# Row maxima over two PSUM banks at a time in a fused attention and mixture-of-experts block

## Chip, cores and metric

One core of a Trainium2 chip runs the whole block. The metric is the device time of one execution in microseconds (us). TensorE is named PE here (PEld for its weight loads), VectorE is DVE, ScalarE is ACT, GpSimd is POOL and SyncE is SP.

## What is computed

Four sequences of 1024 tokens with 256 channels go through attention (16 heads of 16 channels, rotary position encoding), a residual layer norm, a mixture of 16 experts with two picks a token and a shared expert, and a second layer norm. What matters here is the softmax in attention:

```python
att = jnp.einsum('bhqd,bhkd->bhqk', q, k) * scale
att = jax.nn.softmax(att, axis=-1)
out = jnp.einsum('bhqk,bhkd->bhqd', att, v)
```

The softmax needs the maximum of each row of 1024 keys.

## The kernel before

Attention runs as 16 units, each one sequence and four heads (`UNITS`, `HG`). A unit has 16 steps (`STEPS`): two halves of 512 queries by eight key tiles of 128. In one step PE makes, for each of the four heads, a scores matmul (keys on the partitions, 512 queries as columns) into one of the `scores_ps` banks; ACT takes the exponential from there into `probs`. At the end of the step PE multiplies the `probs` of the step before by the values (`values`, eight matmul records into `acc_ps`).

The maxima are computed ahead of the scores, 12 steps earlier (`LEAD`), from a second product with the queries on the partitions and the keys as columns (`rowmax_scores`). One query tile and one head take two matmuls of 512 keys, `kh` 0 and 1, each into one `rowmax_ps` bank. DVE reduces each bank to one negated maximum for each partition (`take_maxima`, L497). `split_maxima` takes the smaller of the two (L503), splits it into two bf16 parts (L508, L510), PE turns them (`turn_negmax`), DVE copies them (`copy_negmax`) and two DMAs place them as two more rows under the queries (`place_negmax`), so that the scores matmul subtracts the maximum.

PSUM has eight banks of 512 floats: three for `scores_ps`, three for `rowmax_ps` (both counted by `BANKS`), one for `acc_ps`, one for `misc_ps`, which holds projections and transposes.

Every engine runs its instructions in the order written. PE's order in a step is fixed by the loop in `unit`: scores 0, maxima 0, scores 1, maxima 1, scores 2, maxima 2, scores 3, maxima 3, then the values. I write S0 to S3 and M0 to M3 for these matmuls, V for the values, E0 to E3 for the four exponentials. A scores matmul waits until the exponential that read its bank `BANKS` matmuls ago is done (L328); a maxima matmul waits in the same way for the reduction (L315). Between V and the next S0 some steps hold one more piece of work: two steps of a unit a projection (`project_qk`), two a transpose of the output (`turn_out`), two a transpose of the maxima. Behind the exponentials of some steps ACT copies the accumulator (`copy_acc`, twice in a unit) or projected data; between its reductions DVE shuffles (`swap`), splits the maxima and normalises.

The first unit is preceded by an opening (`unit` with `this` false): there PE runs 12 steps of maxima with no scores, and one piece of the value projection for the other sequences in each (`project_v`, which borrows the `scores_ps` banks). The last unit has maxima in its first four steps alone. Units are emitted in a loop over pairs; the step with key tile 3 is the first of a loop pass.

Of the kernel before, what the change touches and what calls it, by code (L numbers as in the profile page):

```python
# [6 lines left out]
P = 128  # L7
B, L, D, HEADS, HD = 4, 1024, 256, 16, 16
# [4 lines left out]
HG = 4  # L13
# [2 lines left out]
KT = L // P  # L16
HALF = 512
STEPS = KT * (L // HALF)
BANKS = 3
CHUNKS = KT // 2  # L20
EXP_COUNT = 2

# [6 lines left out]
ROWS = SLOTS * HD  # L29
# [13 lines left out]
ALU = mybir.AluOpType  # L43
ACT = mybir.ActivationFunctionType
AX = mybir.AxisListType
# [15 lines left out]
def attention(nc, x_t, w_units, cos_t, sin_t, eye, parts_dram, attn, load_weights):  # L61
# [5 lines left out]
    with ExitStack() as ctx:  # L67
        def sb(name, shape, dt=F32):
            return ctx.enter_context(nc.sbuf_tensor(name, shape, dt))

        def ps(name, shape, dt=F32):
            return ctx.enter_context(nc.psum_tensor(name, shape, dt))
# [3 lines left out]


        scores_ps = [ps(f"scores_ps{n}", [P, HALF]) for n in range(BANKS)]
        rowmax_ps = [ps(f"rowmax_ps{n}", [P, HALF]) for n in range(BANKS)]
        acc_ps = ps("acc_ps", [P, HALF])  # L80
        misc_ps = ps("misc_ps", [P, HALF])
        misc_bf = misc_ps[:, :].bitcast(BF16)
# [18 lines left out]
        q_st = [sb(f"q_st{p}", [ROWS + M_ROWS, 2, HG, HALF], BF16) for p in range(2)]  # L101
        k_st = [sb(f"k_st{p}", [ROWS + M_ROWS, HG, L], BF16) for p in range(2)]
        probs = [sb(f"probs{p}", [P, HG, HALF]) for p in range(2)]
        early_x = [probs[p][:, :, :].rearrange("p g n -> p (g n)").rearrange("p (c t) -> p c t", c=2) for p in range(2)]
        halfmax = sb("halfmax", [P, 4, HG, 2])
        negmax = sb("negmax", [P, HG, 4])
        negmax_parts = sb("negmax_parts", [P, M_ROWS, HG, 4], BF16)
        negmax_t = sb("negmax_t", [M_ROWS * HG * 4, P], BF16)
        acc_sb = sb("acc_sb", [P, HALF])
# [27 lines left out]
        rowmax_ready = sem("rowmax_ready")  # L137
        rowmax_read = sem("rowmax_read")
        negmax_step = sem("negmax_step")
        negmax_ready = sem("negmax_ready")  # L140
# [127 lines left out]
        def _(pe):  # L268
# [37 lines left out]
            def rowmax_scores(v, par, m, n, first=False):  # L306

                if m == 0 and n == 0:
                    pe.wait_ge(k_loaded, (v + 1) * (SLOTS * 16))
                    pe.wait_ge(q_loaded, (v + 1) * (SLOTS * 16))  # L310
                r = 4 * m + n
                qt, g, kh = r // 8, r % 8 // 2, r % 2
                if not (first and r < BANKS):

                    pe.wait_ge(rowmax_read, v * (4 * STEPS) + max(0, r - (BANKS - 1)))  # L315
                nc.tensor.matmul(rowmax_ps[r % BANKS][:, :], q_st[par][0:ROWS, qt // 4, g, qt % 4 * P:(qt % 4 + 1) * P],  # L316
                                 k_st[par][0:ROWS, g, kh * HALF:(kh + 1) * HALF], start=True, stop=True)\
                    .then_inc(rowmax_ready, 1)

# [91 lines left out]
            project_qk(0, 0, 0)  # L411
            pe.wait_ge(raw_copied, 1)
            project_qk(0, 0, 1)
            for i in range(BANKS):
                project_v(i)
            units(pe, unit)

# [67 lines left out]
        @block.vector  # L485
        def _(dve):
            swap_mask = [lane ^ 1 for lane in range(32)]

            def swap(v, h):
                wait_apart(dve, (consts, 3 * 16), (raw_copied, v * 2 + h + 1))  # L490
                nc.vector.stream_shuffle(swapped[:, h, :], raw[:, h, :], swap_mask).then_inc(swap_done, 1)  # L491

            def take_maxima(v, m):
                for r in range(4 * m, 4 * m + 4):
                    qt, g, kh = r // 8, r % 8 // 2, r % 2
                    dve.wait_ge(rowmax_ready, v * (4 * STEPS) + (r + 1))
                    nc.vector.tensor_reduce(halfmax[:, qt % 4, g, kh:kh + 1], rowmax_ps[r % BANKS][:, :], AX.X, ALU.max,  # L497
                                            negate=True).then_inc(rowmax_read, 1)

            def split_maxima(v, h, first=False):  # L500
                n = v * 2 + h
                dve.wait_ge(rowmax_read, v * (4 * STEPS) + (h + 1) * (2 * STEPS))
                nc.vector.tensor_tensor(negmax[:, :, :], halfmax[:, :, :, 0].rearrange("p q g -> p g q"),  # L503
                                        halfmax[:, :, :, 1].rearrange("p q g -> p g q"), ALU.min).then_inc(negmax_step, 1)
                dve.wait_ge(negmax_step, n * 2 + 1)
                if not first:
                    dve.wait_ge(negmax_turned, n)
                nc.vector.tensor_copy(negmax_parts[:, 0, :, :], negmax[:, :, :]).then_inc(negmax_step, 1)  # L508
                dve.wait_ge(negmax_step, n * 2 + 2)
                nc.vector.tensor_tensor(negmax_parts[:, 1, :, :], negmax[:, :, :], negmax_parts[:, 0, :, :],  # L510
                                        ALU.subtract).then_inc(negmax_ready, 1)

            def copy_negmax(v, h, first=False):
                n = v * 2 + h
                dve.wait_ge(negmax_turned, n + 1)
                if not first:
                    dve.wait_ge(negmax_placed, n * (M_ROWS * 16))
                nc.vector.tensor_copy(negmax_t[:, :], misc_bf[0:M_ROWS * HG * 4, 0:P]).then_inc(negmax_copied, 1)

            def normalise(v, h):  # L520
                n = v * 2 + h
                dve.wait_ge(out_turned, n + 1)
                out4 = misc_ps[:, :].rearrange("p (t g c) -> p t g c", g=HG, c=VW)
                nc.vector.reciprocal(recip[:, :, :], out4[:, :, :, HD]).then_inc(recip_done, 1)
                dve.wait_ge(recip_done, n + 1)
                dst = attn[:, bass.ds(v * (KT * HG * HD) + h * (4 * HG * HD), 4 * HG * HD)]
                nc.vector.tensor_tensor(dst.rearrange("p (t g d) -> p t g d", g=HG, d=HD), out4[:, :, :, 0:HD],
                                        recip[:, :, :].unsqueeze(3).broadcast_to([P, 4, HG, HD]), ALU.mult).then_inc(out_done, 1)

            def unit(u, par, this, next_, after):  # L530
                if not this:
                    swap(1, 0)
                    swap(1, 1)
                for s in range(CUT, STEPS + CUT):
                    w, wpar, ws, more = maxima_of(u, par, s, this, next_)
                    if more:
                        take_maxima(w, ws)
                    if s == CUT and this:
                        split_maxima(u, 1)
                    if s == CUT + 2 and this and after:  # L540
                        swap(u + 2, 0)
                    if s == CUT + 2 and this:
                        copy_negmax(u, 1)
                    if s == CUT + 5 and this and after:
                        swap(u + 2, 1)
                    if s == 11 and next_:
                        split_maxima(u + 1, 0, first=not this)
                    if s == 11 and this:
                        normalise(u, 0)
                    if s == 13 and next_:  # L550
                        copy_negmax(u + 1, 0, first=not this)
                    if s == STEPS + 2 and this:
                        normalise(u, 1)

            nc.vector.memset(recip[:, :, :], 1.0).then_inc(out_done, 1)
            nc.vector.memset(k_st[0][ROWS:ROWS + M_ROWS, :, :], 1.0).then_inc(ones_set, 1)
            dve.wait_ge(consts, 3 * 16)
            nc.vector.tensor_copy(eye_b[:, :], eye_f[:, :]).then_inc(ones_set, 1)
            swap(0, 0)
            swap(0, 1)  # L560

            nc.vector.tensor_tensor(second_c[:, :], raw[:, 1, :], cos_sb[:, HALF:], ALU.mult).then_inc(second_step, 1)
            dve.wait_ge(swap_done, 2)
            nc.vector.tensor_tensor(second_s[:, :], swapped[:, 1, :], sin_sb[:, HALF:], ALU.mult).then_inc(second_step, 1)
            dve.wait_ge(second_step, 2)
            nc.vector.tensor_tensor(roped[:, 1, :], second_c[:, :], second_s[:, :], ALU.add).then_inc(second_roped, 1)
            dve.wait_ge(second_hi, 1)
            nc.vector.tensor_tensor(second_c[:, :], roped[:, 1, :], part[0][:, 1, :], ALU.subtract).then_inc(second_step, 1)
            nc.vector.tensor_tensor(part[1][:, 1, :], roped[:, 1, :], part[0][:, 1, :], ALU.subtract).then_inc(second_step, 1)
            dve.wait_ge(second_step, 4)  # L570
            nc.vector.tensor_tensor(part[2][:, 1, :], second_c[:, :], part[1][:, 1, :], ALU.subtract).then_inc(second_lo, 1)
            nc.vector.memset(k_st[1][ROWS:ROWS + M_ROWS, :, :], 1.0).then_inc(ones_set, 1)
            units(dve, unit)
# [889 lines left out]
```

## Time and profile before

| | us |
|---|---|
| median of 3 runs (lowest, highest) | 1345.29 (1341.72, 1347.1) |
| the profiled execution | 1346.04 |
| its span, first to last instruction | 1344.1 |
| mean granted TensorE clock, share of full | 0.921 |
| PE, DVE, ACT, POOL busy | 1120.0, 915.9, 675.6, 419.4 |

Busy time is the union of an engine's instructions. A matmul's record is longer than the interval at which such matmuls follow each other, so starts tell more than durations; the same holds for ACT and DVE, whose records overlap when they run back to back. "Idle ... <-" names what released an instruction. Attention fills the span up to about 936 us; the other stages follow it.

### The profile page before, as it was taken

What the parts mean: (1) busy time and instruction counts of PE and PEld (TensorE: products, weight loads), DVE (VectorE), ACT (ScalarE), POOL (GpSimd) and SP (SyncE); (2) the same over time, 40 slices, a digit from 0 to 9 for tenths busy, and PEclk for the clock granted to TensorE, in tenths of its full rate; (3) what the DMA queues carried; (4) which work ended last, traced back from release to release, by engine and by line L of the source; (5) the groups of instructions that cost most, each with busy time, mean ns of one, the idle gap of its engine ahead of it and who ended that gap; (6) DMA issues with size and microseconds to landing.
All of it is one profiled execution on the core that took longest, in us unless ns stands there. A gap on an engine that the chain in (4) does not pass through costs nothing. (4 is left out here: it accounts for less than half of the span.)

```text
span 1344.1 us, 23015 instructions
## 1 busy us (share of the span) xinstructions
PE 1120.0 (83%) x5810; PEld 496.6 (37%) x5811; DVE 915.9 (68%) x1743; ACT 675.6 (50%) x1291; POOL 419.4 (31%) x391
## 2 busy tenths in 40 slices
PE   6599999998998998999999899997989659997000
PEld 3343322332332332332333233331785448876000
DVE  4388886886886886888788688880558644444343
ACT  2137666675675765766667567776222102222012
POOL 4304124032241340422403224000212345551775
PEclk9699999999998998999999899999898869999555
DMA  4631340432413214035033141306440025554344
GB/s 164 139 48 29 48 108 12 63 80 27 75 37 70 55 32 95 28 47 106 12 63 83 24 75 40 67 1 217 131 126 0 1 69 154 154 146 107 98 140 137
DMA packets 69626, 104.42 MB, mean 78 GB/s; under 512 B 11696, under 2 KB 58416, under 8 KB 66480
## 3 DMA queue, kind: packets, MB, share of 16 engines
q1 hardware_dynamic: 62640, 84.77, 27.4%
q0 software_dynamic: 6912, 18.88, 5.5%
q14 instruction: 55, 0.45, 0.1%
q8 instruction: 19, 0.31, 0.1%
HBM read 71.90 MB, written 31.46 MB: 77 GB/s over the span
## 5 line engine op out<-in xcount | busy, mean ns | idle before, releaser
L497 DVE TENSOR_REDUCE halfmax<-rowmax_ps 128x1 f32<-128x512 f32 x1024 | 635.5, 682 | 163.3 <-PE rowmax_ps L316 162.7
L459 ACT ACTIVATE probs<-scores_ps 128x512 f32<-128x512 f32 x1024 | 531.0, 606 | 262.7 <-PE scores_ps L329 226.5
L316 PE MATMUL rowmax_ps<-k_st,q_st 96*128 96x512 bf16 x1024 | 387.3, 382 | 31.9 <-DMA q_st<-parts_dram 19.5
L329 PE MATMUL scores_ps<-q_st,k_st 98*128 98x512 bf16 x1024 | 387.9, 383 | 29.8 <-ACT probs L459 29.2
L341 PE MATMUL acc_ps<-probs,v_sb 128*32 128x512 f32 x2048 | 277.7, 615 | 0.1
L329 PEld LDWEIGHTS scores_ps<-q_st,k_st 98*128 98x128 bf16 x1024 | 98.6, 97 | 301.6 <-ACT probs L459 197.7
L316 PEld LDWEIGHTS rowmax_ps<-k_st,q_st 96*128 96x128 bf16 x1024 | 99.7, 98 | 157.3 <-DVE halfmax L497 62.0
L581 POOL TENSOR_TENSOR term_c<-raw,cos_sb 128x512 f32<-128x512 f32 x31 | 39.4, 1272 | 328.0 <-DVE swapped L491 328.0
L1114 POOL DMA_INDIRECT rows<-rows_dram,fetch_ids x80 | 75.8, 948 | 74.2 <-PE rows_t_ps L1139 40.6
L1150 PE MATMUL gate_up_ps<-weights,rows_t 128*128 x320 | 79.2, 392 | 4.4 <-issue 4.4
L274 PE MATMUL misc_ps<-xt_sb,w_sb 128*128 128x512 f32 x128 | 71.7, 687 | 9.2 <-DMA xt_sb<-in_x_t 7.4
L599 POOL COPY v_sb<-attn 128x512 f32 (+1 forms) x16 | 9.8, 610 | 210.5 <-PE acc_ps L341 209.6
L341 PEld LDWEIGHTS acc_ps<-probs,v_sb 128*32 128x32 f32 x2048 | 40.5, 108 | 86.2 <-ACT probs L459 78.0
L1281 POOL DMA_INDIRECT routed<-out_dram,slots x64 | 62.5, 976 | 21.3 <-issue 21.3
L1183 ACT ACTIVATE gate<-gate_up_ps 128x256 f32<-128x256 f32 x40 | 15.4, 384 | 102.7 <-PE gate_up_ps L1150 102.7
L1150 PEld LDWEIGHTS gate_up_ps<-weights,rows_t 128*128 128x128 f32 x320 | 59.5, 196 | 13.6 <-issue 6.7
L1206 DVE TENSOR_TENSOR hidden<-gate_up_ps,gate 128x256 f32<-128x256 f32 x40 | 17.0, 424 | 68.3 <-ACT gate L1183 68.3
L1330 ACT ACTIVATE normed<-total_g,shift_g,rstd_g 128x256 f32<-128x256 f32 x32 | 16.6, 588 | 86.0 <-DVE shift_g L1313 86.0
L589 POOL TENSOR_TENSOR rest<-roped,part 128x512 f32<-128x512 f32 x31 | 35.9, 1157 | 67.8 <-ACT part L437 67.8
L274 PEld LDWEIGHTS misc_ps<-xt_sb,w_sb 128*128 128x128 f32 x128 | 24.9, 216 | 58.0 <-issue 54.1
L1168 PE MATMUL down_ps<-weights,hidden_t 128*128 x160 | 41.5, 383 | 2.1 <-DVE hidden_t L1212 1.2
L1200 DVE COPY rows_t<-rows_t_ps 128x512 f32<-128x512 f32 x40 | 27.7, 691 | 22.2 <-PE rows_t_ps L1139 22.2
(147 smaller groups left out, 1000.5 us busy)
## 6 DMA issues: line engine op xcount, KB each, us to landing
parts_dram<-part SPq DMA_DIRECT2D x192, 64.0 KB
k_st<-parts_dram SPq DMA_DIRECT2D x96, 128.0 KB, 4.3
q_st<-parts_dram SPq DMA_DIRECT2D x96, 128.0 KB, 7.6
out_dram<-result SPq DMA_DIRECT2D x40, 256.0 KB, 2.2
xt_sb<-in_x_t SPq DMA_DIRECT2D x9, 1024.0 KB, 5.8
weights<-in_gate_up SPq DMA_DIRECT2D x2, 2048.0 KB, 10.0
x_q<-in_x SPq DMA_DIRECT2D x8, 512.0 KB, 5.0
rows_dram<-x SPq DMA_DIRECT2D x8, 512.0 KB, 3.1
```

The lines of the kernel that those rows point to most:

```text
L274: last = nc.tensor.matmul(misc_ps[:, :], w_sb[:, c, 0:2 * HG * HD], xt_sb[:, c, h * HALF:(h + 1) * HALF], start=(c == 0), stop=(c == 1))
L316: nc.tensor.matmul(rowmax_ps[r % BANKS][:, :], q_st[par][0:ROWS, qt // 4, g, qt % 4 * P:(qt % 4 + 1) * P], k_st[par][0:ROWS, g, kh * HALF: ...
L329: nc.tensor.matmul(scores_ps[i % BANKS][:, :], k_st[par][:, g, s % KT * P:(s % KT + 1) * P], q_st[par][:, s // KT, g, :], start=True, stop ...
L341: last = nc.tensor.matmul(acc_ps[g * VW:(g + 1) * VW, :], v_sb[par][:, s % KT, g, :], probs[s % 2][:, g, :], start=(s % KT == 0), stop=(s ...
L459: nc.scalar.activation(probs[vs % 2][:, g, :], scores_ps[(vs * HG + g) % BANKS][:, :], ACT.Exp, scale=SCALE).then_inc(probs_ready, EXP_COUNT)
L497: nc.vector.tensor_reduce(halfmax[:, qt % 4, g, kh:kh + 1], rowmax_ps[r % BANKS][:, :], AX.X, ALU.max, negate=True).then_inc(rowmax_read, 1)
L581: nc.gpsimd.tensor_tensor(term_c[:, :], raw[:, h, :], cos_sb[:, lo:hi], ALU.mult).then_inc(terms_done, 1)
L589: nc.gpsimd.tensor_tensor(rest[:, :], roped[:, h, :], part[0][:, h, :], ALU.subtract).then_inc(mid_done, 1)
L1114: nc.gpsimd.indirect_dma_start(rows[j % (2 * DEEP)][:, :], None, rows_dram, bass.IndirectOffsetOnAxis(fetch_ids[:, j:j + 1], 0)).then_inc( ...
L1150: last = nc.tensor.matmul(gate_up_ps[n][:, t, :], rows_t[n][:, (2 * t + c) * P:(2 * t + c + 1) * P], weights[:, bass.ds(at[t] + c * 2 * F, ...
L1168: last = nc.tensor.matmul(down_ps[n][:, t * D:(t + 1) * D], hidden_t[n][:, t * P:(t + 1) * P], weights[:, bass.ds(at[t] + 4 * F, D)], star ...
L1281: nc.gpsimd.indirect_dma_start(routed[q % DEEP][:, k, t, :], None, out_dram, bass.IndirectOffsetOnAxis(slots[:, at:at + 1], 0)).then_inc(f ...
```

## The change

Each reduction takes two adjacent banks, 1024 keys, and gives the final maximum. The eight banks are dealt out anew: two double banks for the maxima, two single banks for the scores. The `min` of two half maxima goes away, and `negmax` with it; `split_maxima` ends with a wait for its own last instruction. A maxima matmul waits only at the first of two (`kh == 0`), for the reduction of the pair two before. `project_v` rotates over two banks instead of three.

```diff
-BANKS = 3
+BANKS = 2
...
-        rowmax_ps = [ps(f"rowmax_ps{n}", [P, HALF]) for n in range(BANKS)]
+        rowmax_ps = [ps(f"rowmax_ps{n}", [P, L]) for n in range(2)]
...
-                if not (first and r < BANKS):
-
-                    pe.wait_ge(rowmax_read, v * (4 * STEPS) + max(0, r - (BANKS - 1)))
-                nc.tensor.matmul(rowmax_ps[r % BANKS][:, :], q_st[par][0:ROWS, qt // 4, g, qt % 4 * P:(qt % 4 + 1) * P],
+                if kh == 0 and not (first and r < 4):
+
+                    pe.wait_ge(rowmax_read, v * (2 * STEPS) + max(0, r // 2 - 1))
+                nc.tensor.matmul(rowmax_ps[r // 2 % 2][:, kh * HALF:(kh + 1) * HALF], q_st[par][0:ROWS, qt // 4, g, qt % 4 * P:(qt % 4 + 1) * P],
...
-            for i in range(BANKS):
+            for i in range(CHUNKS - 1):
                 project_v(i)
...
-                for r in range(4 * m, 4 * m + 4):
-                    qt, g, kh = r // 8, r % 8 // 2, r % 2
-                    dve.wait_ge(rowmax_ready, v * (4 * STEPS) + (r + 1))
-                    nc.vector.tensor_reduce(halfmax[:, qt % 4, g, kh:kh + 1], rowmax_ps[r % BANKS][:, :], AX.X, ALU.max,
+                for r in range(2 * m, 2 * m + 2):
+                    qt, g = r // 4, r % 4
+                    dve.wait_ge(rowmax_ready, v * (4 * STEPS) + (2 * r + 2))
+                    nc.vector.tensor_reduce(rowmax[:, qt % 4, g:g + 1], rowmax_ps[r % 2][:, :], AX.X, ALU.max,
                                             negate=True).then_inc(rowmax_read, 1)
...
-                nc.vector.tensor_tensor(negmax[:, :, :], halfmax[:, :, :, 0].rearrange("p q g -> p g q"),
-                                        halfmax[:, :, :, 1].rearrange("p q g -> p g q"), ALU.min).then_inc(negmax_step, 1)
-                dve.wait_ge(negmax_step, n * 2 + 1)
...
+                dve.wait_ge(negmax_ready, n + 1)
```

## Rows read from the trace of the kernel before

**Rows 1.** The page's part 5, busy us, mean ns; idle before, releaser

```profile
L497 DVE TENSOR_REDUCE halfmax<-rowmax_ps 128x1 f32<-128x512 f32 x1024 | 635.5, 682 | 163.3 <-PE rowmax_ps L316 162.7
L459 ACT ACTIVATE probs<-scores_ps 128x512 f32<-128x512 f32 x1024 | 531.0, 606 | 262.7 <-PE scores_ps L329 226.5
```

**Rows 2.** Windows: PE, PEld, DVE, ACT, POOL busy us (instructions), granted clock, DMA share, GB/s

```profile
87.40:891.60 804.20, 769.11 (x4092) 244.77 (x4092) 656.18 (x1196) 537.45 (x1045) 209.73 (x182) 0.98 0.30 55
904.00:931.00 27.00, 23.60 (x136) 5.67 (x137) 1.00 (x4) 22.73 (x45) 0.00 (x0) 1.00 0.78 249
414.00:428.00 14.00, 9.85 (x40) 3.16 (x39) 5.82 (x13) 3.78 (x9) 0.00 (x0) 0.76 0.28 37
```

**Rows 3.** Timeline, start us, us, engine: a plain step of unit 7

```profile
469.28 1.07 PE L341 MATMUL acc_ps<-probs,v_sb 128*32 128x512 f32 x8
...
470.28 0.39 PE L329 MATMUL scores_ps<-q_st,k_st 98*128 98x512 bf16 x1
...
470.75 2.06 ACT L459 ACTIVATE probs<-scores_ps 128x512 f32<-128x512 f32 x4 [0.59 <-PE scores_ps L329]
470.92 2.48 DVE L497 TENSOR_REDUCE halfmax<-rowmax_ps 128x1 f32<-128x512 f32 x4 [0.40 <-PE rowmax_ps L316]
...
471.16 0.38 PE L329 MATMUL scores_ps<-q_st,k_st 98*128 98x512 bf16 x1
...
471.60 0.38 PE L329 MATMUL scores_ps<-q_st,k_st 98*128 98x512 bf16 x1
...
472.13 1.06 PE L341 MATMUL acc_ps<-probs,v_sb 128*32 128x512 f32 x8
```

**Rows 4.** Timeline of the last unit, where no maxima are left

```profile
910.42 0.82 PE L329 MATMUL scores_ps<-q_st,k_st 98*128 98x512 bf16 x3
910.90 2.06 ACT L459 ACTIVATE probs<-scores_ps 128x512 f32<-128x512 f32 x4 [0.38 <-PE scores_ps L329]
911.55 0.39 PE L329 MATMUL scores_ps<-q_st,k_st 98*128 98x512 bf16 x1 [0.31 <-ACT probs L459]
...
912.87 0.82 PE L329 MATMUL scores_ps<-q_st,k_st 98*128 98x512 bf16 x3
```

**Rows 5.** Timeline of a step behind a copy of the accumulator

```profile
467.40 0.39 PE L329 MATMUL scores_ps<-q_st,k_st 98*128 98x512 bf16 x1
467.60 0.59 ACT L442 COPY acc_sb<-acc_ps 128x512 f32<-128x512 f32 x1 [0.43 <-PE acc_ps L341]
...
468.09 2.07 ACT L459 ACTIVATE probs<-scores_ps 128x512 f32<-128x512 f32 x4
...
468.74 0.39 PE L329 MATMUL scores_ps<-q_st,k_st 98*128 98x512 bf16 x1
```

**Rows 6.** Timeline of the step in which DVE splits maxima and normalises

```profile
503.51 0.67 DVE L503 TENSOR_TENSOR negmax<-halfmax 128x16 f32<-128x16 f32 x1
...
505.00 0.38 PE L329 MATMUL scores_ps<-q_st,k_st 98*128 98x512 bf16 x1
...
505.99 0.39 PE L316 MATMUL rowmax_ps<-k_st,q_st 96*128 96x512 bf16 x1 [0.61 <-DVE halfmax L497]
```

**Rows 7.** Timeline of one step of the opening, maxima and value projection

```profile
57.18 0.81 PE L316 MATMUL rowmax_ps<-k_st,q_st 96*128 96x512 bf16 x3
...
58.35 0.39 PE L316 MATMUL rowmax_ps<-k_st,q_st 96*128 96x512 bf16 x1 [0.35 <-DVE halfmax L497]
...
60.30 0.81 PE L316 MATMUL rowmax_ps<-k_st,q_st 96*128 96x512 bf16 x3
```

**Rows 8.** Instructions on tile summed, a later stage: duration ns min/median/max

```profile
L773 DVE TENSOR_TENSOR summed<-proj_ps,x_q x8: 1224/1224/1225, 949.6 to 996.8; 128x1024 f32<-128x1024 f32 x8
```

**Rows 9.** Timeline behind the loop's branch, unit 6

```profile
420.85 1.08 ACT L459 ACTIVATE probs<-scores_ps 128x512 f32<-128x512 f32 x2 [5.77 <-issue]
421.50 0.61 PE L329 MATMUL scores_ps<-q_st,k_st 98*128 98x512 bf16 x1 [4.16 <-ACT probs L459]
...
422.47 1.94 PE L341 MATMUL acc_ps<-probs,v_sb 128*32 128x512 f32 x8
```

More of the change, by code:

```diff
@@ L104, in attention @@
         early_x = [probs[p][:, :, :].rearrange("p g n -> p (g n)").rearrange("p (c t) -> p c t", c=2) for p in range(2)]
-        halfmax = sb("halfmax", [P, 4, HG, 2])
-        negmax = sb("negmax", [P, HG, 4])
+        rowmax = sb("rowmax", [P, 4, HG])
         negmax_parts = sb("negmax_parts", [P, M_ROWS, HG, 4], BF16)
@@ L501, in split_maxima @@
                 n = v * 2 + h
-                dve.wait_ge(rowmax_read, v * (4 * STEPS) + (h + 1) * (2 * STEPS))
-                nc.vector.tensor_tensor(negmax[:, :, :], halfmax[:, :, :, 0].rearrange("p q g -> p g q"),
-                                        halfmax[:, :, :, 1].rearrange("p q g -> p g q"), ALU.min).then_inc(negmax_step, 1)
-                dve.wait_ge(negmax_step, n * 2 + 1)
+                dve.wait_ge(rowmax_read, v * (2 * STEPS) + (h + 1) * STEPS)
                 if not first:
                     dve.wait_ge(negmax_turned, n)
-                nc.vector.tensor_copy(negmax_parts[:, 0, :, :], negmax[:, :, :]).then_inc(negmax_step, 1)
-                dve.wait_ge(negmax_step, n * 2 + 2)
-                nc.vector.tensor_tensor(negmax_parts[:, 1, :, :], negmax[:, :, :], negmax_parts[:, 0, :, :],
+                nc.vector.tensor_copy(negmax_parts[:, 0, :, :], rowmax[:, :, :].rearrange("p q g -> p g q")).then_inc(negmax_step, 1)
+                dve.wait_ge(negmax_step, n + 1)
+                nc.vector.tensor_tensor(negmax_parts[:, 1, :, :], rowmax[:, :, :].rearrange("p q g -> p g q"), negmax_parts[:, 0, :, :],
                                         ALU.subtract).then_inc(negmax_ready, 1)
+                dve.wait_ge(negmax_ready, n + 1)
             def copy_negmax(v, h, first=False):
```

## The prediction

> **What bounds the kernel now.** I read the page's groups first, then the busy time by stretches, then the timeline of single steps, since a mean over 256 steps hides which wait ends last in one.
>
> DVE is the engine that the change relieves: 1024 reductions, 635.5 us busy. Yet it idles 162.7 us waiting for the maxima matmuls, and ACT idles 226.5 us waiting for scores [rows 1]. Both wait for PE, which in the units is busy 769 of 804 us at a clock of 0.98 of full, 2.4 GHz being full [rows 2]. So the question is what PE itself waits for.
>
> A plain step shows it [rows 3]. Take S0 (470.28) as zero. S2 starts at 0.88 and S3 at 1.32, so scores and maxima matmuls follow each other every 0.22 us with nothing between them. V starts at 1.85, that is 0.31 behind M3 (which is at 1.32 + 0.22 = 1.54), and the S0 behind a V comes 1.00 later (469.28 to 470.28). Sum: 1.54 + 0.31 + 1.00 = 2.85 us a step. DVE's four reductions take 2.48 of it and start 0.40 idle; ACT's four exponentials take 2.06 and start 0.59 idle. In a plain step PE's own stream is the bound, and nothing on DVE is.
>
> **The loop that the change tightens.** A scores matmul may start only when the exponential that read its bank is done. The length of this loop is seen where it binds already: the last unit has no maxima between the scores, so three scores matmuls go out 0.22 apart and the fourth must wait [rows 4]. There S0 is at 910.42, E0 at 910.90 (0.48 later), and S3, which reuses S0's bank, at 911.55, 0.65 behind the start of E0. So **one turn is 0.48 + 0.65 = 1.13 us** from a scores matmul to the next one in the same bank. Elsewhere: E0 0.47 behind S0 [rows 3], S3 0.65 behind E0 behind a copy [rows 5] and across the loop's branch [rows 9]. With three banks S3 is due at 1.32 in a plain step by PE's order alone, later than 1.13: the loop is hidden by 0.19 us. With two banks it is S2 that waits for E0, and S2 is due at 0.88.
>
> **Plain step after.** S0 at 0, S1 at 0.44, E0 at 0.47. Exponentials follow each other by (2.06 - 0.606) / 3 = 0.485 [rows 1, 3], so E1 is at 0.955. S2 at 0.47 + 0.65 = 1.12 instead of 0.88. S3 at the later of 1.12 + 0.44 = 1.56 and E1 + 0.65 = 1.605, so 1.605 instead of 1.32. M3 at 1.825, V at 2.135, next S0 at 3.135. E2 (1.12 + 0.47 = 1.59) and E3 (2.08) are done by 2.24 and 2.73, so the next S0 and S1 wait for nothing. The step grows from 2.85 to about 3.14: **+0.29 us**. V cannot fill the gap, since PE keeps the order written: M2, S3, M3, V and then the next step all stand behind S2, and ACT and DVE wait for those.
>
> **Steps with other work.** A projection or a transpose stands between V and S0, outside the loop, and adds what it adds today. Behind a copy of the accumulator (twice a unit) E0 comes 0.69 behind S0, not 0.47, because that copy waits for V; S3 is at 1.34 today [rows 5], so only a little is lost. After: S2 at 0.69 + 0.65 = 1.34, S3 at 0.69 + 0.485 + 0.65 = 1.825, 0.22 more than in a plain step. Other copies on ACT lie in its idle time, which grows from 0.6 to some 0.9 a step.
>
> **DVE's part.** No row has a 1024-wide reduction. Its price lies between nothing lost (two of 512 back to back cost 2 x (2.48 - 0.682) / 3 = 1.20) and 2 x 0.682 = 1.36. The nearest row is a DVE operation over 1024 floats out of two PSUM banks: 1.224 [rows 8]; I take that. A pair's reduction starts only when its second matmul is done: M0 is at 0.22 and the first reduction at 0.64 (470.92), 0.42 behind it [rows 3], so the first one runs from 0.66 + 0.42 = 1.08 to 2.30, the second, ready at 1.825 + 0.42 = 2.25, to 3.53. The next M0 needs the first, at 3.14 + 0.22 = 3.36; the next M2 needs the second, at 3.14 + 1.34 = 4.48. Both have about 1 us to spare, which covers the shuffles and the normalising. So the waits for reductions go: in the step with split and normalising, M3 comes 0.99 behind S3 instead of 0.22, 0.77 lost once a unit [rows 6]. I take 0.9 a unit, with an estimated 0.1 for steps with a shuffle. The removed `min` (0.67 in that step) and the added wait at the end of the split both lie in DVE's slack: nothing on the path. If that slack were gone, the added wait would hold the normalising and the next reductions behind it.
>
> In the opening M3 waits for the first reduction: 1.17 behind M0 (57.18 to 58.35) instead of 0.65; the step is 3.12 (57.18 to 60.30) [rows 7]. Four matmuls fit in two double banks, so 0.52 goes, in 11 steps: -5.7 us. The value projection's two banks cost nothing there: ACT's copy of a chunk is done a whole step before its bank comes back.
>
> **Other ends.** Behind the loop's branch ACT is away 5.77 us for its instructions, and the waiting scores matmul starts 0.65 behind the first exponential, at half clock [rows 9]. Three scores matmuls are ahead of that today, two after, so S2, M2, S3, M3 stand behind the stall instead of S3, M3: two matmuls at 0.44 (twice 0.22), 0.9 later, 0.6 beyond the step's 0.29. The loop's seven passes have six such branches. In the last unit, its twelve steps without maxima: S2 at 1.13, S3 at 0.48 + 0.485 + 0.65 = 1.615 instead of 1.13: +0.48 each. The DMA waits of the opening and all stages behind attention stay as they are; stacks and parts of later units are moved past nothing.
>
> **Sum**, against the profiled execution of 1346.0 (0.06% above the median, so the same number serves):
> - 15 units: 16 x 0.29 + 2 x 0.22 - 0.9 = 4.2 each, 63
> - last unit: 12 x 0.48 + 4 x 0.29 = 7
> - six loop branches: 6 x 0.6 = 3.6
> - opening: -5.7
>
> Together +68: **1414 us**.
>
> **Merging or splitting.** The rows say that DVE is not the saturated engine: idle 0.40 in a plain step [rows 3], and holding PE only in the step of [rows 6]. The Trainium skill's page Perfetto Trace Analysis, section Optimizing Scalar/DVE Operations, says that larger operations help a saturated engine, and that breaking instructions up may help where an unsaturated one makes bubbles on others. By that rule a merged reduction would hold PE longer, which is rival 3 below at its price; the trace agrees that DVE is unsaturated, but the arithmetic above leaves the merged reductions about 1 us of room.
>
> **Rivals.**
> 1. *Faster: the loop stays hidden.* If a turn takes no more than 0.88 us between two scores matmuls, S2 starts on time and only the gains are left: 15 x 0.9 + 5.7 = 19 us, 1327 us. For it: no scores matmul is late in a plain step today. Against it: that follows from 1.13 < 1.32, and [rows 4, 5, 9] give 0.65 from exponential to matmul each time. 6%.
> 2. *Slower: the clock falls.* PE's idle share rises. A stall of 4.16 us [rows 9] came with a mean clock of 0.76 over 14 us, that is, a part of it at 1.2 GHz [rows 2]; stalls of 0.31 in every 2.45 us, an eighth, left it at 1.00 [rows 2, 4]. A plain step after has 0.29 in 3.14, less than that; a step of the last unit has 0.97 of 2.93, which no row has. At half clock such a step is about 4 x 0.44 + 1.94 + 0.1 = 3.8, so +0.9 x 12 = 10 us: 1424, in my range. In the units a step would be 8 x 0.44 + 2 = 5.5 instead of 3.14; with a tenth of 240 steps at half clock, +57: 1471. 5%. The Trainium skill's page TensorE: Matmul & The Clock Gate, section A second HAM failure mode: psum-queue depth-cycling, tells of PE idling briefly between groups as it cycles through PSUM and its clock oscillating; the last unit, with such stalls at a clock of 1.00, does not agree.
> 3. *Slower: the wide reduction is dear.* DVE binds from 3.14 / 2 = 1.57 us a reduction. At 1.8 a step takes 3.6: +0.46 x 240 = 110 more, 1524. Against: 1.36 at most by today's rows, and 1.224 for the nearest [rows 8]. 3%.
> 4. *The reduction isn't one stream*, but two banks at the price of two instructions: 1.20 to 1.36, no time on the path, 1414 again. In the forecast's share.
>
> **Chances.** The forecast with its bounds 86%. Its bounds: a step's growth of 0.22 (E0 0.04 sooner, no second wait at S3) to 0.40 (a weight load of 0.10 uncovered) moves the sum by 16 x 15 x -0.07 = -17 to +26; the opening and the branches by 5 each way. Range 1392 to 1442. Faster by over 0.5% (what a measurement of this kernel can tell from no change) 0.06, within 0.02, slower 0.92.
>
> **What would show it.** Right: in a plain step S2 at 1.12 behind S0 with PE idle on the exponential, S3 at 1.6, step 3.14; wide reductions near 1.22 and DVE idle more; no M waiting for a reduction; opening steps of 2.6; last unit's steps of 2.93. Wrong: S2 at 0.88; a granted clock in the units well under 0.98; reductions over 1.5.

## The result and the profile after

The changed kernel took 1407.2 us (median of 4 runs, 1406.3 to 1407.8) against 1343.5 before: a ratio of 1.047, 95% interval 1.044 to 1.050. It is slower, as forecast. Its profiled execution took 1407.8 us, 61.7 more than that of the kernel before.

The page's groups after, in the columns of [rows 1] (L496 is the reduction, L458 the exponential, L328 scores, L315 maxima):

```profile
L496 DVE TENSOR_REDUCE rowmax<-rowmax_ps 128x1 f32<-128x1024 f32 x512 | 616.8, 1224 | 248.0 <-PE rowmax_ps L315 244.2
L458 ACT ACTIVATE probs<-scores_ps 128x512 f32<-128x512 f32 x1024 | 556.3, 595 | 296.6 <-PE scores_ps L328 253.9
L328 PE MATMUL scores_ps<-q_st,k_st 98*128 98x512 bf16 x1024 | 395.9, 389 | 58.9 <-ACT probs L458 41.9
L315 PE MATMUL rowmax_ps<-k_st,q_st 96*128 96x512 bf16 x1024 | 387.5, 384 | 19.5 <-DMA q_st<-parts_dram 18.6
```

The wide reduction takes 1224 ns, as much as the row it was priced by [rows 8]. DVE and ACT both idle more than before, still for PE. PE's recorded idle time before scores is 58.9 us, 41.9 of it for the exponential, and before maxima hardly anything but the opening's DMA. These idle times understate what PE loses, since a matmul's record runs on behind the moment at which the next could start; the starts tell it.

A plain step of unit 6, timeline, to be read beside [rows 3]:

```profile
483.87 0.39 PE L328 MATMUL scores_ps<-q_st,k_st 98*128 98x512 bf16 x1
...
484.34 2.22 ACT L458 ACTIVATE probs<-scores_ps 128x512 f32<-128x512 f32 x4 [0.93 <-PE scores_ps L328]
...
484.95 2.40 DVE L496 TENSOR_REDUCE rowmax<-rowmax_ps 128x1 f32<-128x1024 f32 x2 [0.75 <-PE rowmax_ps L315]
485.00 0.39 PE L328 MATMUL scores_ps<-q_st,k_st 98*128 98x512 bf16 x1
...
485.48 0.39 PE L328 MATMUL scores_ps<-q_st,k_st 98*128 98x512 bf16 x1
...
486.02 1.07 PE L340 MATMUL acc_ps<-probs,v_sb 128*32 128x512 f32 x8
487.02 0.39 PE L328 MATMUL scores_ps<-q_st,k_st 98*128 98x512 bf16 x1
```

With S0 at zero: E0 0.47, S2 1.13 (0.88 before), S3 1.61 (1.32), V 2.15, next S0 3.15 (2.85). S2 starts 0.66 behind E0's start. DVE's idle time in a step rises from 0.40 to 0.75 us.

Four other stretches of the kernel after, timeline again: a step behind the copy of the accumulator [rows 5], the last two matmuls before V in the step in which DVE splits maxima and normalises [rows 6], a step of the last unit [rows 4], two steps of the opening [rows 7]:

```profile
490.25 0.39 PE L328 MATMUL scores_ps<-q_st,k_st 98*128 98x512 bf16 x1
490.46 0.58 ACT L441 COPY acc_sb<-acc_ps 128x512 f32<-128x512 f32 x1 [0.66 <-PE acc_ps L340]
...
490.94 2.23 ACT L458 ACTIVATE probs<-scores_ps 128x512 f32<-128x512 f32 x4
...
491.60 0.39 PE L328 MATMUL scores_ps<-q_st,k_st 98*128 98x512 bf16 x1 [0.30 <-ACT probs L458]
...
493.63 0.39 PE L328 MATMUL scores_ps<-q_st,k_st 98*128 98x512 bf16 x1
...
531.61 0.39 PE L328 MATMUL scores_ps<-q_st,k_st 98*128 98x512 bf16 x1
...
531.83 0.38 PE L315 MATMUL rowmax_ps<-k_st,q_st 96*128 96x512 bf16 x1
...
968.40 0.61 PE L328 MATMUL scores_ps<-q_st,k_st 98*128 98x512 bf16 x2
968.88 2.22 ACT L458 ACTIVATE probs<-scores_ps 128x512 f32<-128x512 f32 x4 [0.71 <-PE scores_ps L328]
969.53 0.88 PE L328 MATMUL scores_ps<-q_st,k_st 98*128 98x512 bf16 x2 [0.52 <-ACT probs L458]
...
971.33 0.60 PE L328 MATMUL scores_ps<-q_st,k_st 98*128 98x512 bf16 x2
...
53.22 1.03 PE L315 MATMUL rowmax_ps<-k_st,q_st 96*128 96x512 bf16 x4
...
55.81 1.06 PE L315 MATMUL rowmax_ps<-k_st,q_st 96*128 96x512 bf16 x4
```

The step behind the copy takes 3.38 (490.25 to 493.63): its first exponential starts 0.69 behind S0, and S2 waits for it. In the step of [rows 6] M3 now follows S3 by 0.22 instead of 0.99; from S0 to S0 that step took 3.62 before and takes 3.14 here. The last unit's step takes 2.93 instead of 2.45. The opening's step takes 2.59 instead of 3.12: its four maxima go out in one piece, none waits for a reduction, and the first exponential of the units starts at 81.2 instead of 87.4.

The clock, by windows of the units and of the last unit (columns as in [rows 2]):

```profile
81.20:946.80 865.60, 814.07 (x4092) 221.05 (x4093) 631.53 (x686) 562.17 (x1045) 209.94 (x182) 0.98 0.28 51
950.00:995.00 45.00, 37.01 (x200) 8.38 (x198) 9.19 (x13) 32.95 (x62) 0.00 (x0) 1.00 0.47 149
```

It is 0.98 of full in the units, as before, and 1.00 in the last unit, where PE now waits longest in each step.

### The profile page after: what moved, and what is told of

It reads as the page before. It is cut to its first block and busy times, and to the rows that moved or that the text cites. A ratio compares the mean times of both kernels' runs of the same rounds, so it can differ in the third digit from the quotient of the medians.

```text
span 1405.9 us, 21592 instructions
## 1 busy us (share of the span) xinstructions
PE 1164.0 (83%) x5810; PEld 471.6 (34%) x5811; DVE 888.5 (63%) x1199; ACT 701.9 (50%) x1291; POOL 420.8 (30%) x391
## 5 line engine op out<-in xcount | busy, mean ns | idle before, releaser
L496 DVE TENSOR_REDUCE rowmax<-rowmax_ps 128x1 f32<-128x1024 f32 x512 | 616.8, 1224 | 248.0 <-PE rowmax_ps L315 244.2
L458 ACT ACTIVATE probs<-scores_ps 128x512 f32<-128x512 f32 x1024 | 556.3, 595 | 296.6 <-PE scores_ps L328 253.9
L328 PE MATMUL scores_ps<-q_st,k_st 98*128 98x512 bf16 x1024 | 395.9, 389 | 58.9 <-ACT probs L458 41.9
L315 PE MATMUL rowmax_ps<-k_st,q_st 96*128 96x512 bf16 x1024 | 387.5, 384 | 19.5 <-DMA q_st<-parts_dram 18.6
L328 PEld LDWEIGHTS scores_ps<-q_st,k_st 98*128 98x128 bf16 x1024 | 98.1, 97 | 455.0 <-ACT probs L458 416.1
L315 PEld LDWEIGHTS rowmax_ps<-k_st,q_st 96*128 96x128 bf16 x1024 | 99.6, 98 | 67.1 <-issue 29.9
```

What stands on the lines that cost most here:

```text
L315: nc.tensor.matmul(rowmax_ps[r // 2 % 2][:, kh * HALF:(kh + 1) * HALF], q_st[par][0:ROWS, qt // 4, g, qt % 4 * P:(qt % 4 + 1) * P], k_st[p ...
L328: nc.tensor.matmul(scores_ps[i % BANKS][:, :], k_st[par][:, g, s % KT * P:(s % KT + 1) * P], q_st[par][:, s // KT, g, :], start=True, stop ...
L458: nc.scalar.activation(probs[vs % 2][:, g, :], scores_ps[(vs * HG + g) % BANKS][:, :], ACT.Exp, scale=SCALE).then_inc(probs_ready, EXP_COUNT)
L496: nc.vector.tensor_reduce(rowmax[:, qt % 4, g:g + 1], rowmax_ps[r % 2][:, :], AX.X, ALU.max, negate=True).then_inc(rowmax_read, 1)
```

## Experiments

The two sides of the change are taken apart first, then the loop through the score banks is made tighter and looser. Each ratio is to the kernel before, run beside it on the same chip; the diffs are shortened to the lines that matter.

### Two score banks alone

```diff
# kernel before, PE and ACT; three banks stay allocated
-                    pe.wait_ge(probs_ready, ... + max(0, i - (BANKS - 1)) * EXP_COUNT)
-                nc.tensor.matmul(scores_ps[i % BANKS][:, :], ...
+                    pe.wait_ge(probs_ready, ... + max(0, i - (TURN - 1)) * EXP_COUNT)    # TURN = 2
+                nc.tensor.matmul(scores_ps[i % TURN][:, :], ...
```

> The kernel before, with its 512-wide reductions and three maxima banks, but the scores rotate over two of their three banks. Theory (the loop scores, exponential, scores through two banks): S2 at 1.12 instead of 0.88, S3 at 1.61 instead of 1.32, a plain step of 3.14 to 3.15 as in the changed kernel; the opening keeps its 3.12 a step (+6 against the changed kernel), some waits for reductions remain (up to 0.9 a unit): 1410 to 1425 us. Rival (the wide reduction or the double banks make the time): no change, 1344. If ACT's idle time at the loop's branch is 4.9 here too, ACT's later arrival shortened it in the changed kernel; if 5.8, the change in DVE's program did.

Measured: 1411.8 us, ratio 1.049 (1.046 to 1.052). Timeline of a plain step:

```profile
489.03 0.39 PE L330 MATMUL scores_ps<-q_st,k_st 98*128 98x512 bf16 x1
...
489.51 2.22 ACT L460 ACTIVATE probs<-scores_ps 128x512 f32<-128x512 f32 x4 [0.93 <-PE scores_ps L330]
489.68 2.48 DVE L498 TENSOR_REDUCE halfmax<-rowmax_ps 128x1 f32<-128x512 f32 x4 [0.67 <-PE rowmax_ps L317]
...
490.16 0.39 PE L330 MATMUL scores_ps<-q_st,k_st 98*128 98x512 bf16 x1
...
492.18 0.39 PE L330 MATMUL scores_ps<-q_st,k_st 98*128 98x512 bf16 x1
```

S2 at 1.13 and a step of 3.15, as in the changed kernel, with the old reductions. The whole loss is here. The changed kernel is 4.6 us faster than this one, and its opening alone ends 5.6 us earlier (first exponential at 81.2 against 86.8): so in the units the wide reductions bring nothing further that can be told from none. The longer step gives the narrow ones time too: the step of [rows 6] takes 3.17 here, 3.62 in the kernel before and 3.14 in the changed one, and the units without a loop branch take 55.7 on the mean in both kernels with two score banks.

### One score bank

The same edit with `TURN = 1`.

> The kernel before, but all scores go through one bank, so each scores matmul waits for the exponential just before it. Theory: S0 to S3 at 0, 1.12, 2.24, 3.36, V at 3.89, a step of 4.89; 244 steps with maxima at +2.04 are +498, twelve of the last unit at +2.22 are +27, copies +7, waits for reductions gone -13: about 1865 us with the clock at full in the units. Rival on the clock (idle time of PE in short pieces lowers it): a step at half clock is 4 x 1.3 + 0.4 + 0.3 + 1.9, some 6.9 us, so towards 2300 us if it fell for good, with the granted clock of the units well under 0.9.

Measured: 2152.8 us, ratio 1.600 (1.593 to 1.606), between the two. The windows show the units, then a stretch at half clock and one of which more than half is at full clock:

```profile
190.00:1640.00 1450.00, 1146.47 (x3833) 239.56 (x3832) 676.31 (x1118) 575.00 (x979) 194.70 (x170) 0.71 0.15 29
505.70:512.70 7.00, 5.96 (x17) 0.89 (x16) 2.77 (x4) 2.40 (x5) 0.00 (x0) 0.50 0.93 131
530.00:535.00 5.00, 3.35 (x15) 0.73 (x14) 3.45 (x7) 2.39 (x4) 0.00 (x0) 0.82 0.00 2
```

Two turns of the loop in those stretches, from the timeline (L330 scores, L460 exponential):

```profile
511.10 0.60 ACT L460 ACTIVATE probs<-scores_ps 128x512 f32<-128x512 f32 x1 [0.76 <-PE scores_ps L330]
...
511.75 0.61 PE L330 MATMUL scores_ps<-q_st,k_st 98*128 98x512 bf16 x1 [0.32 <-ACT probs L460]
...
531.24 0.60 ACT L460 ACTIVATE probs<-scores_ps 128x512 f32<-128x512 f32 x1 [0.54 <-PE scores_ps L330]
...
531.89 0.39 PE L330 MATMUL scores_ps<-q_st,k_st 98*128 98x512 bf16 x1 [0.53 <-ACT probs L460]
```

At either clock the scores matmul starts 0.65 behind the start of the exponential (511.10 to 511.75, 531.24 to 531.89): that part of the loop does not depend on PE's clock. Steps at full clock took 4.94, at half clock 6.90, against 4.89 and 6.9 expected, so the loop is priced right. What was open is the clock: it went back and forth between its two levels all through the units, 0.71 on the mean. So the rival about the clock names a real danger, met here, with PE held three times in a step, before S1, S2 and S3 (0.32 and 0.53 in the lines above). In the changed kernel it stayed at 0.98 in the units.

### Narrow reductions in the changed kernel

```diff
-  nc.vector.tensor_reduce(rowmax[...], rowmax_ps[r % 2][:, :], AX.X, ALU.max, ...
+  nc.vector.tensor_reduce(rowmax[...], rowmax_ps[r % 2][:, 0:HALF], AX.X, ALU.max, ...
```

> The changed kernel, but each reduction reads only the first 512 of its 1024 keys (the maxima are then over half the keys, which shifts the exponent and leaves the softmax). This takes the width off DVE and leaves its two instructions a step. Theory (DVE is off the path): the same time as the changed kernel, 1404 to 1409, reductions of 0.68, DVE's idle time up by 0.5 x 512 = 280 us. Rival (the wide reduction holds PE): 20 us or more less than the changed kernel.

Measured: 1403.9 us, ratio 1.043 (1.040 to 1.046). The group of the reduction on the page:

```profile
L496 DVE TENSOR_REDUCE rowmax<-rowmax_ps 128x1 f32<-128x512 f32 x512 | 353.2, 692 | 483.3 <-PE rowmax_ps L315 482.3
```

264 us of DVE's time went (616.8 to 353.2) and 235 us came back as idle time (248.0 to 483.3); the kernel gained 3.3 us, and the two intervals overlap. DVE is off the path in the changed kernel.

### Narrow reductions in the kernel before

```diff
-  nc.vector.tensor_reduce(halfmax[...], rowmax_ps[r % BANKS][:, :], AX.X, ALU.max, ...
+  nc.vector.tensor_reduce(halfmax[...], rowmax_ps[r % BANKS][:, 0:HALF // 2], AX.X, ALU.max, ...
```

> The kernel before, but each reduction reads only the first 256 of its 512 keys (maxima over half the keys). This gives the kernel before the relief on DVE without the loss of a scores bank. Theory: PE's waits for reductions go, 15 x 0.9 to 1.0 and 5.7 in the opening: 1344 - 20 = 1324, plain steps unchanged at 2.85. Rival (DVE bounds the units): 2.48 - 4 x 0.27 = 1.4 of DVE time a step, so a plain step well under 2.85 and more than 50 us less.

Measured: 1329.4 us, ratio 0.989 (0.986 to 0.992): 16 us of the 20 expected. The reductions take 424.1 us of DVE here, against 635.5 before and 616.8 in the changed kernel. So this is far more relief than the change gives, and it is worth a quarter of the 66 us that the run with two score banks alone lost. Plain steps stayed at 2.85. Most of the missing 4 us lies in the opening: its steps went from 3.12 to 2.85 and not to 2.6, since M3 still waits for a reduction with three maxima banks, and the first scores matmul comes 3.2 earlier instead of 5.7. In the step of [rows 6] the wait did not go altogether either:

```profile
494.17 1.18 DVE L508 CAST negmax_parts<-negmax 128x16 bf16<-128x16 f32 x1
...
496.18 0.38 PE L329 MATMUL scores_ps<-q_st,k_st 98*128 98x512 bf16 x1
...
496.68 0.39 PE L316 MATMUL rowmax_ps<-k_st,q_st 96*128 96x512 bf16 x1
```

M3 is still 0.50 behind S3 here, where 0.22 is free: one small conversion took 1.18 us and held DVE, and the normalising stands behind it. In the kernel before the same conversion takes 0.17, and the operation stretched there is the `min` (0.67 in [rows 6]). In both kernels the stretched operation ends 0.03 to 0.04 behind an operation of POOL that ran beside it (L592, which ends at 495.31 here and at 504.13 beside [rows 6]), in each of the 14 units that have it. That DVE waits there for POOL fits, but was not tested.

### Another order on PE, after and before

```diff
-  for g in range(HG):
-      scores(..., g); rowmax_scores(..., g)
+  # S0 M0 S1 M1 M2 S2 M3 S3
+  ORDER = [("s", 0), ("m", 0), ("s", 1), ("m", 1), ("m", 2), ("s", 2), ("m", 3), ("s", 3)]
```

In the changed kernel:

> The changed kernel with one change of PE's order: S0 M0 S1 M1 M2 S2 M3 S3, so that a maxima matmul fills the time in which S2 waits for the first exponential. Theory (the loss is the loop through two score banks as this order exposes it): S2 at 1.12, S3 at 1.61 with M3 between them, V at 1.92, a plain step of 2.92 instead of 3.15; M2 now has only 0.2 us to spare on the reduction of the step before, so up to 1.2 us a unit of waits for reductions come back: 1352 to 1372. Rival (wide reductions, double banks or the clock cost the time): no change, 1407.

Measured: 1363.8 us, ratio 1.014 (1.010 to 1.017): 43 us of the 64 lost came back by the order of eight matmuls.

```profile
489.63 0.39 PE L329 MATMUL scores_ps<-q_st,k_st 98*128 98x512 bf16 x1
...
490.30 0.59 PE L316 MATMUL rowmax_ps<-k_st,q_st 96*128 96x512 bf16 x2
...
490.76 0.39 PE L329 MATMUL scores_ps<-q_st,k_st 98*128 98x512 bf16 x1
...
491.25 0.39 PE L329 MATMUL scores_ps<-q_st,k_st 98*128 98x512 bf16 x1
491.57 1.06 PE L341 MATMUL acc_ps<-probs,v_sb 128*32 128x512 f32 x8
```

S2 is at 1.13 again, but between S1 and S2 there are now two maxima matmuls instead of one, and M3 lies in the wait before S3. So V, which follows S3 directly, starts at 1.94 and not at 2.15. A plain step is 2.93.

In the kernel before, as a control:

> Control: the kernel before with the same new order. With three score banks S2 and S3 wait for nothing, so the order has nothing to fill; M3 comes at 1.32 instead of 1.54 and waits for the first reduction (start 0.64, end 1.33), which puts it at 1.4 and the step at 2.9 to 2.95: 1350 to 1372, no faster than before. Rival (the order is better in itself): 1335 or less.

Measured: 1365.3 us, ratio 1.016 (1.012 to 1.020).

```profile
488.03 0.39 PE L330 MATMUL scores_ps<-q_st,k_st 98*128 98x512 bf16 x1
...
489.42 0.39 PE L317 MATMUL rowmax_ps<-k_st,q_st 96*128 96x512 bf16 x1
...
489.96 0.64 PE L342 MATMUL acc_ps<-probs,v_sb 128*32 128x512 f32 x4
```

M3 could go at 1.32 in this order, but it waits for the first reduction until 1.39 and so holds S3 and V: V at 1.93, a step of 2.93. The order is no better in itself. It helps where S2 waits and costs where the maxima do.

### More banks in the last unit

```diff
# from key tile 4 of the last unit on
-  scores_ps[i % BANKS]
+  (rowmax_ps + scores_ps)[(i - 16) % 6]      # waits for the exponential six scores back
```

In the kernel before:

> The kernel before, but in the last unit, from key tile 4 on, when no maxima are left, the scores rotate over six banks (three score banks and three maxima banks). Theory: the wait of 0.31 a step for the exponential goes, the step is PE's 4 x 0.22 + 0.09 + 1.00 = 1.97 or ACT's 4 x 0.485 = 1.94 instead of 2.45, 12 x 0.45 = 5 us less: 1340, ratio 0.996. Rival (something else sets the 2.45): no change.

Measured: 1339.1 us, ratio 0.996 (0.995 to 0.998). Timeline of one such step (L339 scores, L351 values):

```profile
906.90 0.82 PE L339 MATMUL rowmax_ps<-q_st,k_st 98*128 98x512 bf16 x3
...
907.56 0.38 PE L339 MATMUL scores_ps<-q_st,k_st 98*128 98x512 bf16 x1
907.87 1.06 PE L351 MATMUL acc_ps<-probs,v_sb 128*32 128x512 f32 x8
...
908.87 0.60 PE L339 MATMUL scores_ps<-q_st,k_st 98*128 98x512 bf16 x2
```

The four scores go out in one piece and the step takes 1.97. With two, three and six banks a plain step of these twelve takes 2.93, 2.45 and 1.97. The third bank is worth 0.48, and the other three together another 0.48, with which no scores matmul waits any more; whether a fourth alone would do was not run.

With the changed kernel and the new order:

> The changed kernel with the new order of e3 and, in the last unit from key tile 4 on, the scores over six banks (two score banks and the four banks of the maxima). Theory: the last unit's steps go from 2.93 to the 1.97 that e7 showed, 12 x 0.96 = 11.5 us less than e3: 1352, still slower than the kernel before, since the plain step of 2.93 is bound by the second exponential and three score banks are gone. Rival (the order was all that was lost): equal to e7, 1339.

Measured: 1351.8 us, ratio 1.005 (1.002 to 1.007). The 12 us came, and the layout with two score banks still loses: the kernel before with the same last unit takes 1339.1.

### The change's gain without its cost

The opening does not need the third score bank, since the value projection there runs on two. So it can be lent to the maxima for 48 matmuls.

```diff
# kernel before with the edit of the last unit
-  rowmax_ps[r % BANKS]
+  (rowmax_ps + scores_ps[2:3])[r % 4] if spread else rowmax_ps[r % BANKS]     # spread: opening, r < 48
...
-  scores_ps[i % BANKS]       # value projection
+  scores_ps[i % 2]
...
+  if first and i == 0:       # in the second version: i == 2
+      pe.wait_ge(rowmax_read, 48)
```

> The kernel before with the last unit over six banks and, in the opening alone, the maxima over four banks (the value projection needs only two of the three score banks there). This takes the changed kernel's gain in the opening without its cost. Theory: opening steps of 2.6 instead of 3.12, 11 x 0.52 = 5.7, and 5 in the last unit: 1344 - 11 = 1333, ratio 0.992. Rival: the opening's gain is lost again in the first unit, 1339.

Measured: 1337.8 us, ratio 0.995 (0.993 to 0.997): near the rival's 1339 and not the 1333 of the theory. The opening's steps take 2.59, but the first scores matmul then waits for the reductions:

```profile
81.74 0.38 PE L347 MATMUL scores_ps<-q_st,k_st 98*128 98x512 bf16 x1 [2.02 <-DVE halfmax L515]
...
83.08 0.63 PE L347 MATMUL scores_ps<-q_st,k_st 98*128 98x512 bf16 x1
```

The matmul at 83.08 already has the duration that goes with half clock. The wait was at the wrong matmul: only the third scores matmul uses the lent bank.

> As e9, but the wait for the opening's last reductions stands at the third scores matmul, which is the first to use a lent bank, and no longer at the first. In e9 that wait held PE 2.02 us and a stretch at half clock followed. Theory: both go, 2 to 4 us less than e9: 1334 to 1336, ratio 0.992 to 0.994. Rival (what follows is bound elsewhere): as e9, 1338.

Measured: 1332.4 us, ratio 0.991 (0.989 to 0.994). The same place:

```profile
79.42 0.38 PE L348 MATMUL scores_ps<-q_st,k_st 98*128 98x512 bf16 x1
...
81.44 0.39 PE L348 MATMUL scores_ps<-q_st,k_st 98*128 98x512 bf16 x1 [0.21 <-DVE halfmax L516]
```

The first scores matmul starts 2.3 us earlier, the third waits 0.21, and the clock stays up (1.00 from 82 to 86, against 0.62 there in the run before). Yet from the first scores matmul to the first V the two runs take about the same, 5.24 and 5.33: here PE waits for reductions at other matmuls instead (0.46 at the first of the maxima), so the 2.3 is all that is gained at this place. The ratio fell by 0.0036, some 5 us and more than the 2 to 4 expected; where the rest comes from was not traced. This version is faster than both kernels.

## The prediction, step by step

- **The loop.** Forecast as 0.47 + 0.65; measured 0.47 + 0.66 in the plain step. S2 1.12 and S3 1.605 against 1.13 and 1.61, the step 3.14 against 3.15. That it is this loop, and not the wide reductions or the double banks, is shown by the run with two score banks alone (4.9% slower without them) and by the order on PE, which brings back two thirds.
- **Copies and the last unit.** Behind a copy 3.36 forecast, 3.38 measured; in the last unit 2.93 and 2.93.
- **DVE.** 1.224 forecast, 1.224 measured; two such reductions back to back take 2.40, against 2.48 for the four narrow ones of a plain step [rows 3]. No maxima matmul of a plain step waits. Half the width changes nothing that can be told from none. The relief was sized at 0.9 a unit; the units without a loop branch (seven of them) went from 51.5 to 55.7 on the mean, +4.2 as summed. But the relief is not the merged reductions' own, as the prediction took it to be: the run with two score banks alone has units as short with narrow ones, so the longer step is enough to let these waits go. Whether wide reductions would do it in a step of 2.85, as rival 1 assumed, no run shows. Of the gain only the opening's is left to the change, and there four banks with narrow reductions do as well (2.59 a step with the lent bank).
- **Opening.** -5.7 forecast, 6.2 by the start of the first exponential.
- **The step that missed: the loop's branches.** I added 0.6 for each beyond the step's own growth, 3.6 together, and held ACT's absence fixed. The six units that hold a branch grew by 3.9 on the mean (57.6 to 61.4) and not by 4.8. ACT's idle time there shrank. In the table of waits the kernel before has 36.2 us of it in seven pieces, the longest 6.0; six of these lie at the branches, 5.85 on the mean. After, and with two score banks alone, all six are at the branches (us in total, times, longest):

```profile
ACT probs L458 <- issue: 29.3, 6, 5.2
```

```profile
ACT probs L460 <- issue: 28.8, 6, 5.5
```

  The mean went from 5.85 to 4.89, 0.96 less, which is the size of the miss: what was mis-sized is the absence, held fixed, and the 0.6 is not contradicted. It shrank as much with the old program on DVE, so DVE's shorter program is not what did it. That ACT comes later to a branch whose instructions arrive at much the same time fits, but was only argued. Nor is it sure that the change did it: in the runs above that keep three score banks ACT's absences at a branch lie anywhere between 3.6 and 6.3. So the cause stays open. Six times 0.9 is 5.4 of the 6.3 us by which the sum of 68 exceeds the 61.7 measured.
- **Rivals.** The loop did not stay hidden. The clock stayed at 0.98, and at 1.00 in the last unit with a third of the step idle, where half clock had been priced at 10 us. It does fall with one bank, so the rival failed for this change and not in general. What sets the two cases apart was not shown: a single wait in a step at full clock is as long in the one as in the other, 0.52 in the last unit here and 0.53 with one bank. The wide reduction is not dear. The Trainium skill's page TensorE: Matmul & The Clock Gate, section A second HAM failure mode: psum-queue depth-cycling, describes short waits between matmul groups that make the clock go back and forth: the run with one score bank agrees (0.71 on the mean), the changed kernel with two does not (0.98).
- **The range.** Its upper end was added up 3 short: 1414 + 26 + 5 is 1445 and not 1442. Nothing hangs on it.

## What to carry to other kernels

Before taking a buffer from a rotation, measure one turn of the loop through it (here scores to exponential to scores, 1.13 us) and compare it with the time at which the next use falls due with one buffer less; the engine's utilisation does not show that it was hidden by 0.19 us. Relief on an engine that waits for another is worth only the few steps in which it makes the other wait. A fixed order on the bound engine decides what fills such a wait: the same matmuls in another order gave back 43 of 64 us, and a score bank lent to the maxima for the opening, which does not need it, gave the opening's gain without the loss.

## Not expected

With one score bank PE's clock went back and forth between its two levels in steps whose stalls, three in each, were mostly only 0.3 to 0.5 us, at a cost of 2.0 us a step (4.94 to 6.90), while 0.52 before S2 and the shorter wait before S3 of each step in the last unit of the changed kernel left it at full. And the waits for reductions inside the units went without any wide reduction, by the longer step alone: the run with two score banks alone was expected to keep up to 0.9 us of them a unit, and its units are as long as those of the changed kernel.
